# Weight splits of the first expert mixture moved from GpSimd to ScalarE and VectorE, expert numbers packed into two words, tile comparison moved beside a tile's own result

**Trace summary.** The page is one execution under the profiler, slowest core; times in us unless marked ns, Lnnn a source line. Parts: engine busy times, 40 slices in busy tenths (PEclk is TensorE's granted clock), DMA queues, the critical chain, the costliest instruction groups (busy, mean ns, idle before and its releaser), DMA issues.

```text
span 675.4 us, 16297 instructions
## 1 busy us (share of the span) xinstructions
PE 568.0 (84%) x5385; PEld 289.1 (43%) x5385; DVE 527.3 (78%) x1125; ACT 331.5 (49%) x659; POOL 274.0 (41%) x480
## 2 busy tenths in 40 slices
PE   3596479778698678996899999999999778996997
PEld 2242136665266334553344444444344334554443
DVE  6795954637688896885779999999999796675897
ACT  4474027555456353343345555555555564333654
POOL 4768900001038505877224444444444110225362
PEclk9699779999889999998799999999999999998999
DMA  9310001003200000000256666666666300000110
GB/s 323 115 61 1 0 1 65 3 2 84 62 3 3 1 0 3 2 2 2 54 125 183 167 179 172 167 181 169 171 175 170 95 1 1 3 2 13 42 53 35
DMA packets 34752, 48.88 MB, mean 72 GB/s; under 512 B 6860, under 2 KB 26904, under 8 KB 34056
## 3 DMA queue, kind: packets, MB, share of 16 engines
q1 hardware_dynamic: 34264, 47.39, 25.3%
q10 hardware_dynamic: 432, 0.73, 0.3%
HBM read 47.28 MB, written 0.82 MB: 71 GB/s over the span
## 4 chain that ended last, share of the span: by engine, by line
PE 43%; DVE 41%; ACT 6%; issue 4%; POOL 4%; DMA 1%; DVEq 0%; ACTq 0%; SPq 0%; POOLq 0%
PE PS L226 29%; DVE PS L1054 8%; DVE SHARED L1203 4%; DVE SHARED L1690 4%; PE PS L1922 2%; PE PS L1338 2%; DVE PS L1067 2%; ACT SHARED L1003 2%; ACT SHARED L1032 2%; PE PS L1928 2%; DVE MB L1816 2%; PE PS L1794 2%; DVE PS L1816 2%; DVE STAT L386 1%; DVE REC L1936 1%
## 5 line engine op out<-in xcount | busy, mean ns | idle before, releaser
L226 PE MATMUL PS<-XH,UH 128*128 128x512 f16 x232 | 91.1, 393 | 5.3 <-DVE PS L1054 3.3
L1032 ACT ACTIVATE SHARED<-PS 128x512 f16<-128x512 f32 x96 | 57.1, 597 | 72.6 <-DVE PS L1067 67.9
L226 PE MATMUL PS<-XL,UH 128*128 128x512 f16 x232 | 90.4, 390 | 0.0
L226 PE MATMUL PS<-XH,UL 128*128 128x512 f16 x232 | 90.0, 388 | 0.0
L1903 ACT ACTIVATE SHARED<-PS 128x512 f32<-128x512 f32 x96 | 52.1, 594 | 64.0 <-PE PS L226 48.8
L226 PE MATMUL PS<-SHARED,DNH 128*128 128x512 f16 x232 | 69.0, 379 | 4.6 <-DVE SHARED L1203 4.6
L961 POOL CAST DNH<-DF 128x128 f16<-128x128 f32 x58 | 19.6, 337 | 119.1 <-DMA DF<-in_down 92.6
L1203 DVE TENSOR_TENSOR SHARED<-PS,SHARED 128x512 f16<-128x512 f32 x96 | 62.1, 686 | 6.8 <-ACT SHARED L1032 3.4
L1003 ACT ACTIVATE SHARED<-PS 128x512 f32<-128x512 f32 x96 | 57.2, 597 | 20.0 <-PE PS L226 15.0
L1067 DVE TENSOR_TENSOR PS<-PS,SHARED 128x512 f32<-128x512 f32 x92 | 59.7, 694 | 3.8
L1054 DVE TENSOR_TENSOR PS<-SHARED,PS 128x1024 f32<-128x1024 f32 x46 | 56.6, 1230 | 6.7 <-PE PS L226 0.7
(11 more groups left out here) (332 smaller groups left out, 1299.8 us busy)
## 6 DMA issues: line engine op xcount, KB each, us to landing
SHARED<-w_rows_dram SPq DMA_DIRECT2D x31, 384.0 KB, 3.6
SHARED<-w_rows_dram SPq DMA_DIRECT2D x30, 256.0 KB, 3.8
UF<-in_up SPq DMA_DIRECT2D x58, 128.0 KB, 3.3
SHARED<-w_rows_dram SPq DMA_DIRECT2D x31, 128.0 KB, 2.7
DF<-in_down SPq DMA_DIRECT2D x58, 64.0 KB, 3.0
V<-in_up SPq DMA_DIRECT2D x2, 1024.0 KB, 9.4
V<-in_down SPq DMA_DIRECT2D x2, 1024.0 KB, 5.1
SHARED<-t_values_dram SPq DMA_DIRECT2D x2, 1024.0 KB, 10.6
```

What stands on the lines that cost most here:

```text
L226: last = pe.matmul(dst, l, r, start=start and i == 0, stop=stop and i == len(pairs) - 1)
L1032: act.activation(HHI[:, u, hf, :], bank(4 + hf) if m == 1 else HF[:, hf, :], ACT.Copy).then_inc(sem("e_high"), 1)
```

**Starting point.**

| What | us |
|---|---|
| median of three runs (lowest, highest) | 675.7 (675.07, 680.52) |
| profiled execution, and the span of its trace | 677.23, 675.4 |
| busy PE / DVE / ACT / POOL over the span | 568.0 / 527.3 / 331.5 / 274.0 |
| the two scans of the gates on DVE (L541, L545), each 128x128 | 2.30, 2.30 |
| end of the last normalised batch, XN (L736) | 64.16 |
| first gather matmul (L1338) starts; its 16 matmuls, the next gather's 16 | 89.33; 6.05, 3.45 |
| first tile goes down (L226 on W2H) | 103.7 |
| DVE ready to add the mixture's result to X (L1599) | 157.78 |

**Reference program.**

```python
x = x + tanh(g_xattn[0]) * mlstm(layernorm(x), ctx, ctx)
def _L0_ffn_ref(x, Wr, br, W1, b1, W2, b2):       # 8 experts, width 512
    logits = xf @ Wr.T + br
    expert_idx = argmax(logits, axis=-1)
    h = relu(einsum('td,efd->etf', xf, W1) + b1[:, None, :])
    y = einsum('etf,efd->etd', h, W2) + b2[:, None, :]
    out = y[expert_idx, arange(xf.shape[0])]
```

**Patch.** W1 is split at the end of the recurrence and W2 during the routing, the high half on ScalarE, the low half on VectorE; GpSimd splits nothing. Its clears of three buffers come first and those of the staging buffer follow the W2 splits one by one. The 15 expert numbers are packed, three bits each, into two integers, so TensorE loads two values and gets its 15 by shift and mask. The mask of tile i is made after that tile's own result, where it was made two tiles ahead after a wait for the scatter; the late preparation steps of the next layers sit at other tiles.

```diff
+        def weights_act(act, n, q):
+            act.wait_ge(sem(f"ld_w{q // 2}"), 16 * n + 16)
+            hi = (W1H, W2H)[n][:, quarter(q), :].rearrange("p e n -> p (e n)")
+            act.activation(hi, WSTAGE[:, 1024 * q:1024 * q + 1024], ACT.Copy).then_inc(sem("s_w_high"), 1)
+        def weights_dve(dve, n, q):
+            dve.wait_ge(sem("s_w_high"), 4 * n + q + 1)
+            hi, lo = (w[:, quarter(q), :].rearrange("p e n -> p (e n)") for w in ((W1H, W1L), (W2H, W2L))[n])
+            dve.tensor_tensor(lo, WSTAGE[:, 1024 * q:1024 * q + 1024], hi, ALU.subtract).then_inc(sem("s_w"), 1)
 # mlstm_act
+            weights_act(act, 0, 0)
+            weights_act(act, 0, 1)
             next_act(act, NB - 4)
+            weights_act(act, 0, 2)
+            weights_act(act, 0, 3)
             next_act(act, NB - 3)
 # mlstm_dve
             next_dve(dve, NB - 2)
+            weights_dve(dve, 0, 0)
+            weights_dve(dve, 0, 1)
             next_dve(dve, NB - 1)
+            weights_dve(dve, 0, 2)
+            weights_dve(dve, 0, 3)
 # mlstm_pool, and the GpSimd program
-            w1_pool(pool, 3)
-            for q in range(3):
-                w1_pool(pool, q)
 # places_dve
-            dve.tensor_scalar(R_EXI, R_EX, -1.0, None, ALU.add).then_inc(sem("r0_step"), 1)
+            step(dve.scalar_tensor_tensor(R_EXF, R_EX, -1.0, SLOT[:, 16:32], ALU.add, ALU.mult))
+            step(dve.tensor_reduce(R_SUM8, R_EXF.rearrange("p (g t) -> p g t", g=2), AX, ALU.add))
+            dve.tensor_copy(R_EXI, R_SUM8).then_inc(sem("r0_step"), 1)
 # moe0_pe
-            ex = [pe.value_load(R_EXI[0:1, i:i + 1], min_val=0, max_val=E0 - 1) for i in range(TILES)]
+            eights = [pe.value_load(R_EXI[0:1, g:g + 1], min_val=0, max_val=8 ** 8 - 1) for g in range(2)]
+            ex = [(eights[i // 8] >> (3 * (i % 8))) & 7 for i in range(TILES)]
 # moe0_act
             rows_act(act)
+            for q in range(4):
+                weights_act(act, 1, q)
 # moe0_dve
             pick_dve(dve, 1)
+            weights_dve(dve, 1, 0)
             bias_dve(dve)
             pick_dve(dve, 2)
-            late_dve(dve, 0)
+            for q in (1, 2, 3):
+                weights_dve(dve, 1, q)
             for i in range(2):
-                put_dve(dve, i)
                 tile_low_dve(dve, i)
             pick_dve(dve, 3)
             for i in range(TILES):
                 tile_y_dve(dve, i)
+                put_dve(dve, i)
+                if i in LATE_AT:
+                    late_dve(dve, LATE_AT.index(i))
                 if i + 2 < TILES:
                     tile_low_dve(dve, i + 2)
-                if 2 <= i < 8:
-                    late_dve(dve, i - 1)
-                if i + 2 < TILES:
-                    put_dve(dve, i + 2)
 # moe_pool, m == 0
-                for q in range(4):
-                    w2_pool(pool, q)
-                pool.wait_ge(sem("s_w"), 16)
-                for b in (0, 1, 2, 3, 4, 6, 7):
+                for b in (4, 6, 7):
+                    pool_zeros(pool, b)
+                for b in range(4):
+                    pool.wait_ge(sem("s_w"), 5 + b)
                     pool_zeros(pool, b)
```

More of the change, by code:

```diff
@@ L195, in gated_mix_program @@
         XQT = sb("XQT", [128, NB, D], fp16)
-        TRI, STEP, SLOT = XQT[:, 0:2, :], QX[:, 0].rearrange("p j s -> p (j s)"), REC[:, 0:16]
-        B1S = REC[:, 16:16 + 4 * TILES]
+        TRI, STEP, SLOT = XQT[:, 0:2, :], QX[:, 0].rearrange("p j s -> p (j s)"), REC[:, 0:32]
+        B1S = REC[:, 32:32 + 4 * TILES]
         YH, YL = ATH, ATL
@@ L203, in gated_mix_program @@
         R_OVER, R_LESS, R_SUM, R_RANK, R_OWN = (small(64 * i, 8, 8) for i in range(5))
[L204 to L207, removed]
+        R_TILE = small(320, 16, E0)
+        R_N, R_AT, R_POS = (piece(7680 + 448 + 8 * i, 8) for i in range(3))
+        R_EX, R_EXF = (piece(7680 + 472 + 16 * i, 16) for i in range(2))
+        R_SUM8, R_EXI = piece(7680 + 504, 2), piece(7680 + 506, 2, i32)
         R_OH = piece(7168, TILES * E0).rearrange("p (t e) -> p t e", e=E0)
@@ L1215, in gated_mix_program @@
         ROUTED = 2 * NB + 2
-        EXPERTS, DIAGONAL = ROUTED + 11, ROUTED + 12
+        EXPERTS, DIAGONAL = ROUTED + 13, ROUTED + 14
         GATHER = ((2, 3), (4, 5), (6, 7), (6, 7))
@@ L1223, in moe0_sp @@
             for q in range(2):
-                sp.wait_ge(sem("s_w"), 4 * q + 4)
+                sp.wait_ge(sem("s_w"), 2 * q + 2)
                 sp.dma_start(WSTAGE[:, 2048 * q:2048 * q + 2048], t["down0"][:, 2048 * q:2048 * q + 2048])\
@@ L1274, in places_dve @@
             dve.wait_ge(sem("ld_late"), 16 * len(LATE))
-            step(dve.tensor_tensor(R_TILE, over(R_AT, TILES), along(SLOT[:, 0:TILES], E0), ALU.is_lt))
+            step(dve.tensor_tensor(R_TILE, over(R_AT, 16), along(SLOT[:, 0:16], E0), ALU.is_lt))
             step(dve.tensor_reduce(R_EX, R_TILE, AX, ALU.add))
-            dve.tensor_scalar(R_EXI, R_EX, -1.0, None, ALU.add).then_inc(sem("r0_step"), 1)
+            step(dve.scalar_tensor_tensor(R_EXF, R_EX, -1.0, SLOT[:, 16:32], ALU.add, ALU.mult))
+            step(dve.tensor_reduce(R_SUM8, R_EXF.rearrange("p (g t) -> p g t", g=2), AX, ALU.add))
+            dve.tensor_copy(R_EXI, R_SUM8).then_inc(sem("r0_step"), 1)
             assert at[0] == EXPERTS - 1
@@ L1283, in bias_dve @@
             dve.wait_ge(sem("r0_step"), DIAGONAL + 1)
-            dve.tensor_tensor(R_OH, over(IOTA[:], TILES), along(R_EXF, E0), ALU.is_equal).then_inc(sem("r0_step"), 1)
+            dve.tensor_tensor(R_OH, over(IOTA[:], TILES), along(R_EXF[:, 0:TILES], E0), ALU.is_equal).then_inc(sem("r0_step"), 1)
             dve.wait_ge(sem("r0_step"), DIAGONAL + 2)
@@ L1354, in tile_up_pe @@
             if i == 0:
-                pe.wait_ge(sem("s_w"), 8)
+                pe.wait_ge(sem("s_w"), 4)
             if i >= 2:
@@ L1386, in tile_down_pe @@
             if i == 0:
-                pe.wait_ge(sem("s_w"), 16)
+                pe.wait_ge(sem("s_w"), 8)
                 pe.wait_ge(sem("s_rows"), 4)
@@ L1468, in moe0_act @@
                     gather_act(act, 3)
+        LATE_AT = (0, 1, 3, 5, 6, 8, 10)
         def moe0_dve(dve):
@@ L2437, in _layout @@
     r["step"] = np.broadcast_to(((np.arange(512) + 1) / 128).astype(f16), (128, 512))
-    r["slot"] = ((p[:, None] + 1) / 128 + np.arange(16)).astype(f32)
+    r["slot"] = np.concatenate([(p[:, None] + 1) / 128 + np.arange(16), np.tile(8.0 ** (np.arange(16) % 8), (128, 1))],
+                               axis=1).astype(f32)
     r["sel1f"] = (np.arange(256).reshape(1, 2, 128) // F2 == np.arange(E2)[:, None, None]).astype(f32)
```

**Estimate beforehand.** One serial chain was taken to set the time up to the end of the first mixture. Gates minus 7, end of the recurrence plus 4, routing minus 10.5 and tiles minus 10.5 gave minus 24 us: 652 us, likely 644 to 662.

**After the run.** The kernel now needs 4.3% less time.

The changed kernel takes 648.07 us (median of 4 runs, 646.84 to 650.68) against 677.93 us for the kernel before, run beside it (675.07 to 680.52): a ratio of 0.9566, 95% interval 0.9507 to 0.9624. The profiled execution took 647.32 us, its span is 645.5 us, 29.9 us less than the span before.

The account below looks back on a forecast made before the run.

Parts of the forecast that it names:

- Gates: Gates before the recurrence: without GpSimd's splits, VectorE operations and the two scans are no longer held, about minus 7 us.
- End of the recurrence: End of the recurrence: four VectorE subtractions, about 1.25 us each, hold GpSimd's short operations in turn, plus 4 us.
- Places: Routing, the places: VectorE no longer held by GpSimd, about minus 4.5 us, against 0.5 us for packing.
- Loads: Routing, before the first gather: 15 loads of 0.67 us become two loads and shifts of some 3.5 us, minus 6.5 us.
- Gathers: Routing, gathers: W2 splits on VectorE, with the clears among them, eat what a warmer first gather could bring; no gain.
- Tiles: Tile loop of the first mixture: without the mask's scatter wait a round falls from 3.49 to about 2.7 us, minus 10.5.
- Later layers: Layers after the first mixture: they don't change, so no gain or loss there.

**Why the prediction was right in size, and where its steps were off.**

The forecast was 652 us, 24 us saved; the kernel took 648.07, the two spans differ by 29.9 us. No one part of the change makes the outcome. Three serial waits on one chain went: VectorE being held by GpSimd's weight splits (11.3 us in the gates and the places, against 3.3 us lost at the end of the recurrence), 15 register loads (7.9 us together with a mask ready sooner), and the tile masks' wait for a scatter (9.1 us). The gathers gave 0.7 us. A further 4.1 us came in later layers that the change doesn't touch, most of it through TensorE's clock. Up to the end of the mixture the forecast was 24 us and the traces show 25.8; that the two lie so close is in part luck, as the loads gained 1.4 us more than forecast and the tiles 1.4 us less.

*Gates, forecast minus 7: minus 7.2.* The reading was that a VectorE operation stands still until the GpSimd operation beside it ends. Six VectorE operations there, the two scans among them, took 9.33 us together before and 2.01 us in the changed kernel. With W1's splits back on GpSimd the scans went from 0.42 back to 2.23 and 2.30 us and the recurrence began 7.2 us later. In another run, in which the load landed 0.34 us earlier, a scan that met a cast of 1.09 us lasted 1.14, so the 2.30 us were never the scan's own. The Trainium skill, "SBUF — State Buffer", section "Who interferes with whom", says that VectorE and GpSimd share a pair of ports as an exclusive lock for a whole instruction; the traces agree.

*End of the recurrence, forecast plus 4: plus 3.3.* The mechanism holds: with the four subtractions cut to an eighth of their columns the stage took 35.90 us, for 39.38. I had each of the four subtractions, 1.25 us long, hold GpSimd in turn; what the trace shows is one GpSimd operation held through two subtractions back to back, twice (2.40 and 1.89 us instead of 0.27). The term was 0.7 us too high.

*Places (from the last normalised batch to the expert numbers), forecast minus 4.5 plus 0.5: minus 4.1.* The operations that met a split of W2 fell to their own length: one on 64 columns from 1.65 to 0.23 us, a pair of subtractions of 512 columns from 3.22 to 1.29. No run put W2's splits back alone. But the stage took 15.4 us before, 15.4 with only the masks moved and 15.8 with only the numbers packed, and 11.3 in the changed kernel, 10.9 with the 15 loads put back into it and 10.9 with W1's splits put back, so of the parts of the change only the move of W2's splits is left.

*Loads, forecast minus 6.5: minus 7.9.* The 0.67 us of one load is confirmed: with the 15 loads put back into the changed kernel 10.1 us lie between the expert numbers and the first gather, and it took 655.62 us, 7.5 more (7.8 between the spans of the two traces). The step that was off is the 3.5 us for two loads and the shifts, a term for which no row of the trace had a price. TensorE starts 2.15 us after the numbers are ready, on mask 0 and not on registers, so they take no more than that. The gain has two halves that need each other: with packing alone the kernel before gained only 3.5 us, as GpSimd's clears kept mask 0 at 5.58 us for the 2.19 it takes undisturbed.

*Gathers, forecast nothing, as the W2 splits on VectorE, with the clears among them, would eat what a gather at a higher clock brings: minus 0.7.* The first gather took 5.31 us for 6.05, and those 0.7 us were kept. The clears held nothing: three subtractions in a row, two of them beside clears, took 3.49 us, 1.16 each, and one without a clear beside it 1.22. The page of the Trainium skill named above says in the same section that a VectorE instruction with two SBUF inputs contends with a GpSimd instruction that reads SBUF and not with one that only writes it. The trace agrees; the masks of the kernel before, with one input, were held by the same clears (6.04 us for 2.19), so the kind of VectorE operation matters as well.

*Tiles, forecast 2.7 us a round and minus 10.5: 2.74 us and minus 9.1.* The mask that waited for a scatter held up the low half, for which TensorE waited 10.3 us, and 1.2 us in the changed kernel. This cause was tested alone: with nothing but the mask moved, the kernel before fell to 665.87 us and the stretch from the first tile going down to the add from 53.87 to 43.99 us. I multiplied the gain of a round in the middle, 0.8 us, by 13; the first and the last rounds gain less.

*Later layers, forecast no change: minus 4.1.* This is the step that failed most. Identical instructions ran at a granted clock of 0.50 for the first microseconds of the layer-2 mixture in the kernel before (9 matmuls in 4 us) and at 1.00 in the changed one (16 in 4 us), which gave 3.3 us; the turn to the last layer gave 1.7, and layer 1 had lost 1.0. All six other kernels, whose layers behind the mixture are the same too, were also 2.4 to 4.1 us shorter there than the trace of the kernel before. At the start of the layer-2 mixture itself, the kernel with only the mask moved ran at 1.2 GHz like the kernel before, and the five others, the one with only the numbers packed among them, at 2.4 GHz. In the two traces at 1.2 GHz the matmuls just ahead (512 columns, 0.63 us each) came to 2.4 GHz only 4.7 us after the first of them, in the six others after 1.7 to 2.5 us. So it isn't a gain of the splits or the masks as such. Whether the kernel before meets the low clock there often stays open, with one trace for each kernel.

*What was not in the prediction at all: with long gates the runs spread.* With W1's splits back on GpSimd the median rose by 8.0 us, while the traced execution, of 650.52 us in runs up to 658.33, showed 3.2. With 16 more idle matmuls in those gates the median was 650.77 us and the spread of the runs 2.6 us instead of 7.8. That speaks for TensorE's clock, but the traces of these two kernels don't bear it out: in both TensorE begins the recurrence at 1.2 GHz and is at 2.4 GHz by 29.4 us, and the stage takes 35.8 and 35.6 us. What a low clock can cost there shows in one traced execution, of the kernel before with packed numbers: it was at 0.50 until 40.7 us, and the recurrence took 41.0 us for 36.07. That the long executions lost their time in this way is my reading and is not shown, as none of them was traced. The Trainium skill, "TensorE: Matmul & The Clock Gate", section "What's actually happening", has the low clock as the default that activity lifts; here it had come up by 30 us in the four other traces with gates as long, and in that one it had not by 40 us, with TensorE busy for 14.77 of the last 15 us.

**What to carry to other kernels.**

Compare short operations of VectorE and GpSimd with their neighbours of the same shape: one that lasts as long as a long operation of the other engine and ends with it is being held, and moving the long one is worth the sum of such holdings on the chain, less what the new place holds. Take away two waits that end at the same consumer together, and expect of either alone only the distance to the other. In a pipelined loop, put an operation that waits for an older round behind those that feed the next round.

**What the runs showed of the hardware.**

- Fifteen loads of a value into TensorE's registers took 10.1 us, 0.67 us each, with nothing else to wait for; two loads with 15 shifts and masks fit into 2.15 us.
- A VectorE scan of 128x128 fp32 takes 0.42 us free, 1.14 beside a GpSimd cast of 1.09 us and 2.23 to 2.30 beside a GpSimd subtraction of 2.12 to 2.18 us. The other way round, a one-column GpSimd operation of 0.27 us took 2.40 beside two VectorE subtractions.
- GpSimd's clears held VectorE's fp16 comparisons (6.04 us for eight, 2.19 free) but not its subtractions of two SBUF inputs (1.16 us each, 1.22 without a clear beside it).
- The same matmuls of a later layer ran at 1.2 GHz in two traces and at 2.4 GHz in six, after idle gaps of 1.6 to 1.9 and 0.7 us in all; that cost 3.3 us.
- In one trace TensorE stayed at 1.2 GHz while it was busy for 14.77 of 15 us of a recurrence; in the four others with gates as long it was at 2.4 GHz by 30 us, for the same work.
